# A recommender tower whose feature buffer is turned from sample-by-sample to class-by-class

## The chip, the cores and the metric

One core of a Trainium2 chip. The metric is the device time of the program in microseconds; three runs of the kernel before are given, and one more execution was taken by the hardware profiler.

## The reference

512 samples, one dense vector of 128 numbers and 26 table lookups of 128 numbers each. With the dense vector that makes 27 vectors ("classes") per sample. Cut to what is computed:

```python
e = stack([tbl_n[ids[:, n]] for n in range(26)], axis=1)          # 512 x 26 x 128
combined = concatenate([dense[:, None, :], e], axis=1)            # 512 x 27 x 128
inter = einsum('bfd,bgd->bfg', combined, combined)                # per sample: 27 x 27
z = concatenate([dense, inter[:, upper triangle]], axis=1)        # 128 + 351
h = concatenate([z, dense], axis=1)                               # 607
h = relu(h @ W_top1 + b_top1)                                     # 512
h = relu(h @ W_top2 + b_top2)                                     # 256
y = h @ W_top3                                                    # 512 x 1
```

All inputs are float32. Five tables have 1000 rows, thirteen 1250, seven 12500 and one 125000.

## The kernel before, in words

The work has two parts in time.

**Filling the feature buffer.** `feat` holds the 27 classes of all 512 samples with the 128 numbers of a vector across the partitions. It has 34 slots per sample: slots 27 to 33 repeat classes 0 to 6, so that 32 slots starting at slot 0 and 32 slots starting at slot 2 together meet every pair of classes. Classes come in three ways. The dense vectors are transposed by TensorE. Eight small tables (and a ninth for half of the samples) are loaded whole by SyncE's DMA queue (`load_table`, L185 to L195); ScalarE rounds a table to its high part (`split_hi`, L383), VectorE subtracts to get the low part (L488), VectorE and ScalarE build one-hot matrices (L498; L395 and L401), and TensorE multiplies both parts with them (`hot_products`, L261 and L262) into one of two PSUM buffers that the program calls `h_ps` and `pairs_ps`. The remaining classes are gathered row by row by GpSimd's indirect DMAs (L230, 70 of them, 128 samples each, in the order of sample tiles) and transposed by TensorE (`turn_rows`, L273). Every class ends in a ScalarE copy from PSUM into `feat`: `keep_class` (L407 for the repeated slot, L408) for 512 samples at a time, `keep_rows` (L419 for repeated slots, which no row of the trace names, and L421) for 128 samples of up to four classes.

The order on ScalarE is written out by hand: per table q it makes its one-hots for q+1, splits table q+2, and then copies the product of table q. SyncE loads table q only when the low part of table q-2 is made, because three table buffers go round.

**Four tiles of 128 samples.** For each tile t TensorE runs `gram_products` (L286): 128 products, one per sample, of 32 slots against 32 slots, each put into one of four 32-partition strips of PSUM, so that four consecutive samples use four different strips of the array. VectorE transposes the result (L530) and packs the 351 pairs (L545); TensorE transposes them (L298); layer 1 multiplies the dense class (L309 and L316, moving operand `feat` slot 0) and the pairs (L319); layers 2 and 3 follow (L334, L342). In between, written out in the table `FILL`, TensorE turns and ScalarE keeps the gathered rows of tile t+1. A float32 matmul shows as two MATMUL records in the trace, so a tile's gram has 256 records, and a 128-column product two.

Where `feat` is touched, the free dimensions are (sample, slot): a copy of one class writes single elements 34 elements apart (136 bytes); a gram product reads 32 neighbouring elements for either operand; layer 1 reads 128 elements 34 apart.

Of the kernel before, what the change touches and what calls it, by code (L numbers as in the profile page):

```python
# [13 lines left out]
BATCH, DIM = 512, 128  # L14
TABLES = 26
FEATURES = TABLES + 1
P = 128
# [6 lines left out]
SLOTS = 34  # L24
STAT0, STAT = 2, 32
MOVING = 32
# [54 lines left out]
def dlrm_tower_kernel(nc, dense, ids, hot_ids, tables, w_dense, w_pairs, b1, w2, b2, w3, out):  # L81
# [3 lines left out]
    with ExitStack() as ctx:  # L85
        def sb(name, shape, dt=f32):
            return ctx.enter_context(nc.sbuf_tensor(name, shape, dt))
# [21 lines left out]
        minus_row_no = sb("minus_row_no", [CHUNK, len(counts), most_chunks])  # L109
        dense_sb = sb("dense_sb", [P, TILES, DIM])  # L110
        rows = sb("rows", [P, 2, len(GATHERED), DIM])
        feat = sb("feat", [DIM, BATCH, SLOTS])
        gram = sb("gram", [P, MOVING, STAT])
        pairs = sb("pairs", [P, PAIRS])
        pairs_t = sb("pairs_t", [PAIR_ROWS, PAIR_TILES, P])
# [120 lines left out]
        def _(pe):  # L236
# [39 lines left out]
            def gram_products(t):  # L276
                pe.wait_ge(feat_ready, (t + 1) * NG)
                if t == 0:
                    pe.wait_ge(hot_feat_ready, 1 + len(ONE_HOT))
                if t >= 1:  # L280
                    pe.wait_ge(h1_even, 2 * t)
                    pe.wait_ge(h1_odd, 2 * t)
                for i in range(P // 4):
                    for j in range(4):
                        b = t * P + 32 * j + i
                        last = nc.tensor.matmul(gram_ps[32 * j:32 * j + STAT, i, 0:MOVING],  # L286
                                                feat[:, b, STAT0:STAT0 + STAT], feat[:, b, 0:MOVING],
                                                start=True, stop=True)
                last.then_inc(gram_done, 1)

# [11 lines left out]
            def layer1_dense(t):  # L302
                if t == 0:
                    pe.wait_ge(w1_in, 48)
                    pe.wait_ge(w1x_ready, 1)
                    pe.wait_ge(hot_feat_ready, 1)
                pe.wait_ge(gram_ready, t + 1)
                for m in range(H1C - 1):
                    nc.tensor.matmul(h1_ps[m], w1x[:, m * P:(m + 1) * P], feat[:, t * P:(t + 1) * P, 0],  # L309
                                     start=True, stop=False)  # L310

            def layer1_pairs(t):
                pe.wait_ge(pairs_ready, t + 1)
                for m in range(H1C):
                    if m == H1C - 1:
                        nc.tensor.matmul(h1_ps[m], w1x[:, m * P:(m + 1) * P], feat[:, t * P:(t + 1) * P, 0],  # L316
                                         start=True, stop=False)
                    for n in range(PAIR_TILES):
                        last = nc.tensor.matmul(h1_ps[m], w1p[:, n, m * P:(m + 1) * P], pairs_t[:, n, :],  # L319
                                                start=False, stop=n == PAIR_TILES - 1)  # L320
                    last.then_inc(h1_done, 1)
# [54 lines left out]
        @block.scalar  # L376
        def _(act):
            def split_hi(q, part=0, parts=1):
                first, end = part * chunks(q) // parts, (part + 1) * chunks(q) // parts
                act.wait_ge(table_in[q] if part == 0 else first_table_rest_in, 32)  # L380
                if q >= 3:
                    act.wait_ge(hot_used, chunks_before(q - 2))
                nc.scalar.copy(table_hi[:, q % 3, first:end, :], table[:, q % 3, first:end, :]  # L383
                               ).then_inc(hi_ready, 1)

            def make_hot(q):

                act.wait_ge(hot_ids_in[q], 16)
                if q == 0:
                    act.wait_ge(row_no_ready, 1)  # L390
                for k in range(dve_chunks(q), chunks(q)):
                    n = act_chunks_before(q) + k - dve_chunks(q)
                    if n >= 1:
                        act.wait_ge(act_hot_ready, n)
                    nc.scalar.activation(distance[:, :], hot_ids_sb[:, q, :], ACT.Abs,  # L395
                                         bias=minus_row_no[:, counts.index(chunks(q)), k:k + 1]
                                         ).then_inc(distance_ready, 1)
                    act.wait_ge(distance_ready, n + 1)
                    if n >= ACT_RING:
                        act.wait_ge(hot_used, used_act[n - ACT_RING])  # L400
                    nc.scalar.activation(act_hot[:, n % ACT_RING, :], distance[:, :], ACT.Relu, bias=1.0, scale=-1.0  # L401
                                         ).then_inc(act_hot_ready, 1)

            def keep_class(c, src, lo, hi):

                if c < REPEATED:
                    nc.scalar.copy(feat[:, lo:hi, FEATURES + c], src[:, lo:hi])  # L407
                nc.scalar.copy(feat[:, lo:hi, c], src[:, lo:hi]).then_inc(hot_feat_ready, 1)  # L408

            def keep_rows(t, groups):  # L410
                for g in groups:
                    n = t * NG + g
                    group = gathered_of(t, g)
                    act.wait_ge(rows_turned, n + 1)
                    c0, k = group[0], len(group)
                    own = feat[:, t * P:(t + 1) * P, :]
                    again = min(c0 + k, REPEATED) - c0
                    if again > 0:
                        nc.scalar.copy(own[:, :, FEATURES + c0:FEATURES + c0 + again].rearrange("d b s -> d s b"),  # L419
                                       rows_ps[:, n % 2, 0:again, :])  # L420
                    nc.scalar.copy(own[:, :, c0:c0 + k].rearrange("d b s -> d s b"),  # L421
                                   rows_ps[:, n % 2, 0:k, :]).then_inc(feat_ready, 1)

            def relu1_even(t):
                if t == 0:
                    act.wait_ge(w1_in, 48)
                for m in range(0, H1C, 2):
                    act.wait_ge(h1_done, H1C * t + m + 1)
                    nc.scalar.activation(h1[:, m, :], h1_ps[m], ACT.Relu, bias=b1_sb[:, m:m + 1]).then_inc(h1_even, 1)

            def relu2_even(t):
                if t == 0:
                    act.wait_ge(w2_in, 48)
                act.wait_ge(h2_done, t + 1)
                nc.scalar.activation(h2[:, 0, :], h2_ps[:, 0, 0:P], ACT.Relu, bias=b2_sb[:, 0:1]).then_inc(h2_even, 1)

            def keep_y(t):
                act.wait_ge(y_done, t + 1)
                nc.scalar.copy(y_sb[0:1, t * P:(t + 1) * P], y_ps).then_inc(y_ready, 1)


            split_hi(0, 0, 2)
            split_hi(0, 1, 2)
            make_hot(0)
            split_hi(1)
            for q in range(len(ONE_HOT)):
                if q + 1 < len(ONE_HOT):
                    make_hot(q + 1)
                if q + 2 < len(HOT):
                    split_hi(q + 2)  # L450
                act.wait_ge(hot_used, chunks_before(q + 1))
                if q == 0:
                    act.wait_ge(dense_turned, 1)
                    keep_class(0, dense_ps[:, :, :].rearrange("d t b -> d (t b)"), 0, BATCH)
                if q + 1 < len(ONE_HOT):
                    keep_class(1 + q, hot_ps[q % 2], 0, BATCH)
                else:
                    keep_class(1 + q, hot_ps[q % 2], 0, P)
                    keep_rows(1, [0])
                    keep_class(1 + q, hot_ps[q % 2], P, BATCH)  # L460
                keep_rows(0, FIRST_FILL[q])
            for t in range(TILES):
                before_pairs, after_pairs, after_layer1 = FILL[t]
                if t == TILES - 1:
                    relu2_even(t - 1)
                if t >= 1:
                    keep_y(t - 1)
                keep_rows(t + 1, before_pairs)
                if t == 0:
                    q = len(HOT) - 1  # L470
                    make_hot(q)
                    act.wait_ge(hot_used, chunks_before(q + 1))
                    keep_class(LATE_CLASS, hot_ps[q % 2], LATE_FROM, BATCH)
                keep_rows(t + 1, after_pairs)
                relu1_even(t)
                keep_rows(t + 1, after_layer1)
                if t != TILES - 2:
                    relu2_even(t)
            keep_y(TILES - 1)
# [112 lines left out]
```

## Time and profile before

| what | value |
|---|---|
| median of three runs | 125.4 us (124.86 to 126.2) |
| span of the profiled execution | 124.5 us |
| its own time, beside the span | not listed apart from the runs; the span is 0.9 us under the median |
| busy: TensorE, weight loads, VectorE, ScalarE, GpSimd | 94.9, 80.3, 53.5, 66.2, 76.9 us |
| DMA moved | 14.31 MB |

Times in all rows are microseconds from the start of the span unless marked ns. PE is TensorE's matmul, PEld its weight load, DVE VectorE, ACT ScalarE, POOL GpSimd, SP SyncE (a q after the name is its instruction sequencer). "issue" is time in which an engine waited for nothing that the profile shows.

### The profile page before, as it was taken

What the parts mean: (1) busy time and instruction counts of PE and PEld (TensorE: products, weight loads), DVE (VectorE), ACT (ScalarE), POOL (GpSimd) and SP (SyncE); (2) the same over time, 40 slices, a digit from 0 to 9 for tenths busy, and PEclk for the clock granted to TensorE, in tenths of its full rate; (3) what the DMA queues carried; (4) which work ended last, traced back from release to release, by engine and by line L of the source; (5) the groups of instructions that cost most, each with busy time, mean ns of one, the idle gap of its engine ahead of it and who ended that gap; (6) DMA issues with size and microseconds to landing.
All of it is one profiled execution on the core that took longest, in us unless ns stands there. A gap on an engine that the chain in (4) does not pass through costs nothing.

```text
span 124.5 us, 3394 instructions
## 1 busy us (share of the span) xinstructions
PE 94.9 (76%) x1478; PEld 80.3 (65%) x1478; DVE 53.5 (43%) x116; ACT 66.2 (53%) x89; POOL 76.9 (62%) x77
## 2 busy tenths in 40 slices
PE   0009628908999898929994999969999799839992
PEld 0008417706888685817774999858997689739790
DVE  2048048193967799467059612105211612006211
ACT  4025070499999999799992255307721562301111
POOL 2888878787988778888788878787878720000000
PEclk9999995897799999995899999999999999985999
DMA  2899968558688699995431212121212110000000
GB/s 45 193 237 227 222 150 232 151 176 213 170 221 231 165 264 229 244 220 140 126 105 28 63 47 63 47 63 47 63 47 63 47 47 0 5 0 5 0 0 1
DMA packets 7618, 14.31 MB, mean 115 GB/s; under 512 B 2477, under 2 KB 3501, under 8 KB 7604
## 3 DMA queue, kind: packets, MB, share of 16 engines
q1 hardware_dynamic: 5364, 9.51, 30.3%
q0 software_dynamic: 2240, 4.59, 14.8%
q8 instruction: 11, 0.18, 0.6%
q14 instruction: 3, 0.02, 0.1%
HBM read 14.10 MB, written 0.00 MB: 113 GB/s over the span
## 4 chain that ended last, share of the span: by engine, by line
PE 39%; DMA 25%; ACT 16%; issue 10%; SPq 5%; DVE 3%; ACTq 0%
DMA table<-tbl 25%; PE gram_ps L286 11%; PE h_ps L334 6%; PE gram_ps L319 4%; ACT feat L408 4%; ACT feat L407 4%; PE rows_ps L273 3%; SPq L195 3%; PE gram_ps L309 3%; PE dense_ps L319 3%; ACT distance L395 2%; ACT feat L421 2%; PE pairs_ps L319 2%; ACT table_hi L383 2%; PE dense_ps L309 2%
## 5 line engine op out<-in xcount | busy, mean ns | idle before, releaser
L230 POOL DMA_INDIRECT rows<-tbl,ids_sb x70 | 76.2, 1088 | 22.7 <-issue 20.4
L498 DVE TENSOR_SCALAR hot<-hot_ids_sb,row_no 125x512 fp32r<-125x512 int32 (+1 forms) x68 | 27.0, 467 | 5.3 <-DMA hot_ids_sb<-hot_ids 5.3
L261 PE MATMUL h_ps<-hot,table_hi 125*128 125x512 f32 (+1 forms) x38 | 16.0, 429 | 13.3 <-DVE table_lo L488 9.2
L421 ACT COPY feat<-rows_ps 128x512 f32<-128x512 f32 (+2 forms) x20 | 19.8, 1047 | 7.5 <-PE rows_ps L273 7.4
L488 DVE TENSOR_TENSOR table_lo<-table,table_hi 125x1024 fp32r<-125x1024 f32 (+2 forms) x10 | 12.2, 1225 | 17.2 <-ACT table_hi L383 17.2
L383 ACT CAST table_hi<-table 125x1024 fp32r<-125x1024 f32 (+2 forms) x10 | 10.4, 1040 | 17.1 <-DMA table<-tbl 17.1
L261 PEld LDWEIGHTS h_ps<-hot,table_hi 125*128 125x128 f32 x38 | 8.3, 218 | 15.4 <-DVE table_lo L488 9.2
L286 PE MATMUL gram_ps<-feat 128*32 128x32 f32 x1024 | 13.1, 201 | 6.1 <-issue 4.8
L261 PE MATMUL pairs_ps<-hot,table_hi 125*128 125x512 f32 x30 | 14.1, 469 | 3.7 <-ACT feat L408 2.9
L286 PEld LDWEIGHTS gram_ps<-feat 128*32 128x32 f32 x1024 | 11.1, 111 | 8.3 <-issue 6.9
L262 PE MATMUL h_ps<-hot,table_lo 125*128 125x512 f32 (+1 forms) x38 | 15.2, 410 | 0.0
L262 PE MATMUL pairs_ps<-hot,table_lo 125*128 125x512 f32 x30 | 13.6, 453 | 0.0
L530 DVE STREAM_TRANSPOSE gram<-gram_ps 128x1024 f32<-128x1024 f32 x4 | 5.0, 1247 | 15.0 <-PE gram_ps L286 15.0
L273 PE MATMUL rows_ps<-ident,rows 128*128 128x128 f32 x70 | 10.2, 274 | 0.7 <-issue 0.7
L261 PEld LDWEIGHTS pairs_ps<-hot,table_hi 125*128 125x128 f32 x30 | 6.9, 229 | 5.8 <-ACT feat L408 3.4
L273 PEld LDWEIGHTS rows_ps<-ident,rows 128*128 128x128 f32 x70 | 8.2, 141 | 2.0 <-issue 1.3
L262 PEld LDWEIGHTS h_ps<-hot,table_lo 125*128 125x128 f32 x38 | 8.3, 219 | 1.4
L334 PE MATMUL h_ps<-h,w_sb 128*128 128x128 f32 x64 | 9.0, 296 | 0.0
L395 ACT ACTIVATE distance<-hot_ids_sb,minus_row_no 125x512 f32<-125x512 int32 x12 | 8.7, 721 | 0.1
L334 PEld LDWEIGHTS h_ps<-h,w_sb 128*128 128x128 f32 x64 | 8.4, 209 | 0.1
L408 ACT COPY feat<-h_ps 128x512 f32<-128x512 f32 (+1 forms) x5 | 5.5, 1094 | 4.6 <-PE h_ps L262 4.6
L401 ACT ACTIVATE act_hot<-distance 125x512 fp32r<-125x512 f32 x12 | 7.6, 632 | 0.4
(52 smaller groups left out, 103.0 us busy)
## 6 DMA issues: line engine op xcount, KB each, us to landing
hot_ids_sb<-hot_ids SPq DMA_DIRECT2D x9, 250.0 KB
table<-tbl SPq DMA_DIRECT2D x4, 560.0 KB
table<-tbl SPq DMA_DIRECT2D x4, 448.0 KB
rows<-tbl,ids_sb POOLq DMA_INDIRECT x70, 6.3
w1p<-w_pairs SPq DMA_DIRECT2D x1, 702.0 KB
w1d<-w_dense SPq DMA_DIRECT2D x1, 512.0 KB
w_sb<-w SPq DMA_DIRECT2D x1, 512.0 KB
table<-tbl SPq DMA_DIRECT2D x2, 224.0 KB
```

Of the source, the lines that this page charges most:

```text
L230: nc.gpsimd.indirect_dma_start(rows[:, t % 2, c - GATHER0, :], None, tables[f - 1], bass.IndirectOffsetOnAxis(ap=ids_sb[:, t, f - 1:f], ax ...
L261: nc.tensor.matmul(rows_t, table_hi[:, q % 3, k, :], moving, start=k == 0, stop=False)
L262: nc.tensor.matmul(rows_t, table_lo[:, q % 2, k, :], moving, start=False, stop=k == chunks(q) - 1).then_inc(hot_used, 1)
L273: last = nc.tensor.transpose(rows_ps[:, n % 2, s, :], rows[:, t % 2, c - GATHER0, :], ident[:, :])
L286: last = nc.tensor.matmul(gram_ps[32 * j:32 * j + STAT, i, 0:MOVING], feat[:, b, STAT0:STAT0 + STAT], feat[:, b, 0:MOVING], start=True, st ...
L319: last = nc.tensor.matmul(h1_ps[m], w1p[:, n, m * P:(m + 1) * P], pairs_t[:, n, :], start=False, stop=n == PAIR_TILES - 1)
L334: last = nc.tensor.matmul(h2_ps[:, m, 0:P], w2_sb[:, k, m * P:(m + 1) * P], h1[:, k, :], start=k == 0, stop=k == H1C - 1)
L383: nc.scalar.copy(table_hi[:, q % 3, first:end, :], table[:, q % 3, first:end, :]).then_inc(hi_ready, 1)
L395: nc.scalar.activation(distance[:, :], hot_ids_sb[:, q, :], ACT.Abs, bias=minus_row_no[:, counts.index(chunks(q)), k:k + 1]).then_inc(dist ...
L421: nc.scalar.copy(own[:, :, c0:c0 + k].rearrange("d b s -> d s b"), rows_ps[:, n % 2, 0:k, :]).then_inc(feat_ready, 1)
L488: nc.vector.tensor_tensor(table_lo[:, q % 2, first:end, :], table[:, q % 3, first:end, :], table_hi[:, q % 3, first:end, :], ALU.subtract) ...
L498: nc.vector.tensor_scalar(hot[:, n % HOT_RING, samples(q)], hot_ids_sb[:, q, samples(q)], row_no[:, counts.index(chunks(q)), k:k + 1], Non ...
```

## The change: the two free dimensions of the feature buffer change places

`feat` becomes (slot, sample), and every access is rewritten for that. A class of 512 samples is then 2048 contiguous bytes; neighbouring slots of one sample lie 512 elements (2048 bytes) apart. No instruction is added, removed or moved on any engine: each engine's list is the same before and after, and only the steps inside operands on `feat` differ.

```diff
-        feat = sb("feat", [DIM, BATCH, SLOTS])
+        feat = sb("feat", [DIM, SLOTS, BATCH])
...
                         last = nc.tensor.matmul(gram_ps[32 * j:32 * j + STAT, i, 0:MOVING],
-                                                feat[:, b, STAT0:STAT0 + STAT], feat[:, b, 0:MOVING],
+                                                feat[:, STAT0:STAT0 + STAT, b], feat[:, 0:MOVING, b],
                                                 start=True, stop=True)
...
-                    nc.tensor.matmul(h1_ps[m], w1x[:, m * P:(m + 1) * P], feat[:, t * P:(t + 1) * P, 0],
+                    nc.tensor.matmul(h1_ps[m], w1x[:, m * P:(m + 1) * P], feat[:, 0, t * P:(t + 1) * P],
                                      start=True, stop=False)
...
                 if c < REPEATED:
-                    nc.scalar.copy(feat[:, lo:hi, FEATURES + c], src[:, lo:hi])
-                nc.scalar.copy(feat[:, lo:hi, c], src[:, lo:hi]).then_inc(hot_feat_ready, 1)
+                    nc.scalar.copy(feat[:, FEATURES + c, lo:hi], src[:, lo:hi])
+                nc.scalar.copy(feat[:, c, lo:hi], src[:, lo:hi]).then_inc(hot_feat_ready, 1)
...
-                    own = feat[:, t * P:(t + 1) * P, :]
+                    own = feat[:, :, t * P:(t + 1) * P]
...
-                    nc.scalar.copy(own[:, :, c0:c0 + k].rearrange("d b s -> d s b"),
+                    nc.scalar.copy(own[:, c0:c0 + k, :],
                                    rows_ps[:, n % 2, 0:k, :]).then_inc(feat_ready, 1)
```

## Rows read from the trace of the kernel before

**Rows 1.** Stretches: busy us (count) of PE, PEld, DVE, ACT, POOL, granted clock, DMA.

```profile
24.00:37.00 13.00, 9.42 (x39) 7.43 (x38) 9.27 (x18) 12.94 (x16) 10.56 (x9) 0.87 0.73 195
37.00:53.00 16.00, 14.93 (x69) 11.84 (x68) 12.45 (x26) 15.26 (x19) 12.95 (x11) 1.00 0.87 224
53.00:63.00 10.00, 7.53 (x28) 5.62 (x27) 4.27 (x8) 9.80 (x14) 7.86 (x8) 0.83 0.63 161
93.30:106.90 13.60, 12.02 (x320) 10.49 (x320) 3.49 (x8) 6.08 (x9) 5.51 (x6) 1.00 0.14 36
```

**Rows 2.** Chain that ended last: start, duration, what (records in it).

```profile
37.65 15.03 DMA table<-tbl
...
63.07 0.79 PE gram_ps L286 x52
...
68.03 0.32 PE h_ps L261
...
78.93 0.59 PE gram_ps L286 x46
...
83.97 1.26 DVE gram L530
...
93.28 1.21 PE gram_ps L286 x79
...
96.91 0.40 PE h_ps L342 x4
...
99.19 0.48 PE dense_ps L309 x2
99.67 0.97 PE gram_ps L309 x4
...
102.56 1.34 PE gram_ps L319 x12
103.90 0.49 PE pairs_ps L316 x2
...
105.53 1.37 ACT feat L421 x2
106.90 0.04 issue
106.95 1.88 PE gram_ps L286 x135
108.83 2.19 issue
111.02 0.91 PE gram_ps L286 x57
111.92 2.01 PE h_ps L334 x8
```

**Rows 3.** ScalarE in order of time: start, duration, instruction [idle before].

```profile
9.22 0.63 ACT L383 CAST table_hi<-table 125x512 fp32r<-125x512 f32 x1 [0.82 <-DMA table<-tbl]
9.75 0.72 ACT L395 ACTIVATE distance<-hot_ids_sb,minus_row_no 125x512 f32<-125x512 int32 x1
...
26.28 1.20 ACT L407 COPY feat<-h_ps 128x512 f32<-128x512 f32 x1
27.26 1.20 ACT L408 COPY feat<-h_ps 128x512 f32<-128x512 f32 x1
```

**Rows 4.** The last whole table: cast, low part, and TensorE's first product.

```profile
54.00 1.49 DVE L488 TENSOR_TENSOR table_lo<-table,table_hi 125x1280 fp32r<-125x1280 f32 x1 [2.86 <-ACT table_hi L383]
...
56.06 0.50 PE L261 MATMUL pairs_ps<-hot,table_hi 125*128 125x512 f32 x1 [2.39 <-ACT feat L408]
```

**Rows 5.** Line 286 in the stretch of the last gram: busy PE, PEld (records).

```profile
106.90:112.00 5.10, 2.79 (x256) 2.54 (x256) 0.92 0.02 3
```

**Rows 6.** The last two gathers (tile rows, 99 to 104 us): ns minimum/median/maximum.

```profile
L230 POOL DMA_INDIRECT rows<-tbl,ids_sb x2: 941/942/944, 98.1 to 99.4; - x2
...
DMA to landing us min/median/max: 3.5/3.5/3.5
```

More of the change, by code:

```diff
@@ L315, in layer1_pairs @@
                     if m == H1C - 1:
-                        nc.tensor.matmul(h1_ps[m], w1x[:, m * P:(m + 1) * P], feat[:, t * P:(t + 1) * P, 0],
+                        nc.tensor.matmul(h1_ps[m], w1x[:, m * P:(m + 1) * P], feat[:, 0, t * P:(t + 1) * P],
                                          start=True, stop=False)
@@ L415, in keep_rows @@
                     c0, k = group[0], len(group)
-                    own = feat[:, t * P:(t + 1) * P, :]
+                    own = feat[:, :, t * P:(t + 1) * P]
                     again = min(c0 + k, REPEATED) - c0
                     if again > 0:
-                        nc.scalar.copy(own[:, :, FEATURES + c0:FEATURES + c0 + again].rearrange("d b s -> d s b"),
+                        nc.scalar.copy(own[:, FEATURES + c0:FEATURES + c0 + again, :],
                                        rows_ps[:, n % 2, 0:again, :])
-                    nc.scalar.copy(own[:, :, c0:c0 + k].rearrange("d b s -> d s b"),
+                    nc.scalar.copy(own[:, c0:c0 + k, :],
                                    rows_ps[:, n % 2, 0:k, :]).then_inc(feat_ready, 1)
```

## Prediction

> **What bounds the kernel now.** I read the table of stretches first [rows 1]. Until 63 us ScalarE is the full engine: 12.94 of 13 us between 24 and 37, 15.26 of 16 up to 53, 9.80 of 10 up to 63. It is not alone there: the DMA share is 0.73, then 0.87, and TensorE is busy 14.93 of 16. From 63 us on TensorE leads and ScalarE has room (6.08 of 13.60). The chain of waits [rows 2] says the same in its order: a table transfer that ends at 52.7, then, from 63.07, TensorE almost without a break through four tiles, with ScalarE in it once more at 105.53, where the last gathered rows are copied before the last gram. Third, the gathers [rows 6]: the last one is issued at 99.4 and lands 3.5 later, at 102.9. With a turn (estimated 0.3) and the copy of one class (1.37 for two copies less 0.98 for the larger one, 0.39) the last gram cannot start before about 103.6, however early everything else is. It starts at 106.95. So early work can give at most 3.35 us to the end unless the gathers themselves get quicker, and no gather is touched.
>
> **The change, part by part.** The order of instructions stays; only strides change, in three places.
>
> *ScalarE's copies, from a 136-byte step to neighbouring elements.* In time order [rows 3] a strided copy of 512 takes 1.20 us and the next one starts 0.98 after it; a cast of 512 neighbouring elements takes 0.63 and the next instruction starts 0.53 after it. Each 512-copy should give back 0.45. A PSUM source might hold it up more than the cast's SBUF source; no row shows that, so the bounds are 0 and 0.45, and I take 0.45, since the cast is the same engine and the same count. This opens ScalarE in the first 63 us, but what is late next decides. The last whole table's transfer was issued at 37.65 and landed at 52.68 [rows 2], 15 us for less than a megabyte, so it stood in a queue. Its low part ends at 54.00 + 1.49 = 55.49, and TensorE's product starts at 56.06, held by a ScalarE copy [rows 4]. Relieving that copy alone gives 0.55. Earlier requests could fill the DMA better: if 24 to 37 ran at 0.87 instead of 0.73, its 13 us would take 10.9, 2.1 less. The 2.39 us idle of TensorE [rows 4] stands in a stretch with a granted clock of 0.83 [rows 1]; keeping the clock at full would give up to 0.17 x 10 = 1.7 us. So phase one gains 0.55 at least and 4.4 at most; I take 0.55 + 2.1 = 2.7.
>
> *Layer 1's dense class, from a 136-byte step to neighbouring elements.* At the same granted clock of 1.00 [rows 1] strided records of 128 columns go at 0.97/4 = 243 ns (L309), contiguous ones at 1.34/12 = 112 ns (L319) [rows 2]. Per tile 0.48 + 0.97 + 0.49 = 1.94 us for eight records become 8 x 0.112 = 0.90. That is 1.04 us less in each of four tiles, on the path: 3.1 before the last gram, 1.0 after it.
>
> *The gram, from neighbouring elements to a 2048-byte step, for both operands.* This is the price. Today 256 records keep TensorE busy for 2.79 us [rows 5], 11 ns each, 44 for the four that use the four strips. Around them lie pauses of "issue", 2.19 in the last tile [rows 2], so a gram lasts 4.96, 5.04, 3.63 and 4.97 us in the four tiles (from 63.07, 78.93, 93.28 and 106.95 to 68.03, 83.97, 96.91 and 111.92). No row shows a strided weight load, nor four strided streams in different strips. One strided moving stream is shown: 243/128 = 1.9 ns an element (L309), so 32 elements take 61 ns. If the four strips read beside each other, four records take 61 ns in place of 44, and a gram 64 x 0.061 + 0.2 of lead-in = 4.1 us of TensorE. If they wait for one another, four records take 4 x 61 = 243 ns and a gram 15.8 us. Between them, two at a time: 122 ns, 8.0 us. I take the first, since in the trace four records of 32 go in 44 ns while one record of 128 contiguous columns, as many elements, takes 112: today the strips do run beside each other.
>
> The pauses are the second unknown. If they stay, each gram pays 4.1 - 2.8 = +1.3; if they are hidden under slower execution the gram ends at 4.1 instead of 5.0, -0.9. Nothing tells the two apart, so I take the middle, +0.2 a tile.
>
> The Trainium skill has a rule against this change: in "SBUF — State Buffer", Specifications (TRN2), cache lines are 16 bytes and an access needs two hits on a line for full rate. The trace agrees where it can: 1.9 against 0.9 ns an element at L309 and L319. By that rule alone every gram read goes to the slow rate, which is the 61 ns above, and layer 1 and the copies leave it. Whether four slow streams share one path is told in "TensorE: Matmul & The Clock Gate", Part 2: the array has nine buses, each with its own SBUF read interface, and fourfold column tiling takes eight of them. By that the streams stay apart and the sum is the 4.1; no run here shows it for strided reads.
>
> *The sum.* The last gram's start, without the gathers: 106.95 - 2.7 - 3.1 - 0.45 (one 512-copy at 105.53) = 100.7, plus three grams at +0.2, 101.3. The gathers hold it at 103.6, so it starts there, and it would for any phase-one gain above 0.4. What follows today lasts 124.5 - 106.95 = 17.55; it loses 1.04 and pays 0.2: 16.7. The span comes to 120.3. The profiled span is 0.9 below the runs' median of 125.4, so I expect **121.2 us**. With the pauses staying (+1.3 each): 100.7 + 3.9 = 104.6, then 17.8, 122.4, a time of 123.3. With the pauses hidden: 103.6 + 15.6 = 119.2, a time of 120.1; gathers one microsecond quicker would make that 119. This case's own range is 119 to 123.5.
>
> **Rivals.**
>
> *The strips' strided reads wait for one another; slower.* Place: L286, four times on the path. Two at a time, 8.0 us a gram: with pauses hidden the grams grow by 3.0, 3.0, 4.4 and 3.0, and the span is 100.7 + 10.4 + 16.5 + 3.0 = 130.6; with pauses kept, 5.2 each, 138.0. One at a time, 15.8 us, pauses hidden: 10.8, 10.8, 12.2 and 10.8, span 161.8. As times 131.5 to 138.9, and 162.7. Against it: today's 44 ns. For it: both operands become strided, eight streams at once, all at the same 2048-byte step, and the rows show one at most. The break-even: 100.7 + 3D + 16.5 + D = 124.5 gives D = 1.8 a gram, so four records in about 70 ns with pauses kept, or about 103 with pauses hidden. Beyond that the change loses.
>
> *The gain is not collected.* DMA holds phase one (its share was already 0.87 [rows 1]), only 0.55 is gained, and the grams pay +1.3 each: 106.95 - 0.55 - 3.1 - 0.45 + 3.9 = 106.75, then 17.8, span 124.6, time 125.5. For it: 15.03 us of queueing for that table [rows 2]. Against it: DMA had room in 24 to 37.
>
> **How the numbers follow.** The forecast has a chance of 0.50; strips that wait 0.42, of which 0.27 for about two at a time and 0.15 for nearly one at a time; no gain 0.08. Runs of this kernel tell about 1% from no change, 124.1 to 126.7. The forecast lies below 124.1 except for a tail: 0.46 of its 0.50 is faster, 0.04 the same. The second rival is 0.05 the same and 0.03 slower, the first is slower throughout. So faster 0.46, same 0.09, slower 0.45. The range runs from 118.5 (quicker gathers, hidden pauses) to 140 (two strips at a time, pauses kept); it leaves out the serial strips, 0.15, and a little at the low end. The forecast's own range is 119 to 123.5.
>
> **What would show it.** Right: L407, L408 and L421 copies of 512 near 0.63 us; L309 and L316 records at a spacing of 112 ns; the last gram starting near 103.6, held by the last gathers; L286's busy time in a gram near 4 us. Wrong: L286 busy 8 us or more a gram, with LDWEIGHTS or MATMUL spaced over 25 ns; then each tile is longer by several microseconds, gathers no longer matter and the whole gain of phase one is lost in the first tile. If copies stay at 1.2 us, the source and not the destination set them. What would make the forecast wrong without any of this is a weight load that, read with a step, cannot be hidden behind the product before it in its own strip: 61 + 61 ns for four records, the price of two at a time.

## The result and the profile after

The change made the kernel slower: 135.1 us (median of 4) against 125.8, a ratio of 1.082 (95% interval 1.073 to 1.091). I had forecast 121.2 with a range of 118.5 to 140; the time lies in the range, on the wrong side of no change.

The profiled span is 132.6 us, 8.1 more than the 124.5 before. First the page of the changed kernel, costliest groups (line, engine, operation, names, count | busy us, mean ns | idle before).

```profile
L230 POOL DMA_INDIRECT rows<-tbl,ids_sb x70 | 84.4, 1205 | 23.1 <-issue 20.7
L286 PE MATMUL gram_ps<-feat 128*32 128x32 f32 x1024 | 30.5, 318 | 0.0
L286 PEld LDWEIGHTS gram_ps<-feat 128*32 128x32 f32 x1024 | 29.9, 227 | 0.6 <-issue 0.2
...
L524 DVE TENSOR_TENSOR w1x<-w1d 128x512 f32<-128x512 f32 x1 | 7.1, 7059 | 5.0 <-DMA b_sb<-b 5.0
```

The four grams together now hold TensorE for 30.5 us, 7.6 each. Before, they held it for 3.13, 3.73, 3.44 and 2.79 us, 13.1 together; the last is the one in [rows 5], and L286 in the third is (busy PE, PEld with records; clock; DMA)

```profile
93.00:98.00 5.00, 3.44 (x256) 2.88 (x256) 1.00 0.23 59
```

The last line of the page above is the surprise: adding two 128x512 arrays on VectorE, which has nothing to do with `feat`, took 7.06 us. The instructions in order of time show where it stands.

The changed kernel between 22 and 76 us, engines ACT, POOL, DVE and PE apart (start, duration, instruction, [idle before]):

```profile
22.76 0.58 ACT L407 COPY feat<-dense_ps 128x512 f32<-128x512 f32 x1
23.24 0.59 ACT L408 COPY feat<-dense_ps 128x512 f32<-128x512 f32 x1
...
61.97 6.41 ACT L421 COPY feat<-rows_ps 128x512 f32<-128x512 f32 x1 [0.17 <-PE rows_ps L273]
66.31 3.32 ACT L408 COPY feat<-pairs_ps 128x384 f32<-128x384 f32 x1
...
63.94 8.66 POOL L230 DMA_INDIRECT rows<-tbl,ids_sb  x1 [0.30 <-issue]
...
62.40 7.06 DVE L524 TENSOR_TENSOR w1x<-w1d 128x512 f32<-128x512 f32 x1 [4.98 <-DMA b_sb<-b]
68.20 2.58 DVE L488 TENSOR_TENSOR table_lo<-table,table_hi 125x1280 fp32r<-125x1280 f32 x1
...
71.18 0.36 PE L261 MATMUL h_ps<-hot,table_hi 125*128 125x256 f32 x1 [1.62 <-DVE hot L498]
...
72.53 0.41 PE L262 MATMUL h_ps<-hot,table_lo 125*128 125x256 f32 x1
```

The same three kinds of instruction beside the first gram of the kernel before:

```profile
62.96 1.14 ACT L421 COPY feat<-rows_ps 128x512 f32<-128x512 f32 x1
63.29 0.94 POOL L230 DMA_INDIRECT rows<-tbl,ids_sb  x1 [0.30 <-issue]
64.54 2.09 POOL L230 DMA_INDIRECT rows<-tbl,ids_sb  x1 [0.30 <-issue]
63.72 0.69 DVE L524 TENSOR_TENSOR w1x<-w1d 128x512 f32<-128x512 f32 x1 [5.45 <-DMA b_sb<-b]
```

The copies became short, 0.58 us every 0.48, as forecast. But while the first gram runs (its records start at 61.9 and end at 69.6), ScalarE's next copy takes 6.41 instead of the 0.6 of the others, a gather on GpSimd 8.66 instead of 0.94 to 2.1, and VectorE's addition 7.06 instead of 0.69. VectorE's later work is then late, and TensorE, done with the gram at 69.6, waits 1.62 us for a one-hot. Soon after this wait its granted clock falls (0.50 between 72.5 and 75, the lower of its two levels of 1.2 and 2.4 GHz), and the same 256-column product takes 0.41 instead of 0.28 us. Beside the later grams the effect is weaker: L435 takes 2.76 us and L506 3.60 beside the second, where they took 0.37 and 0.35 before, and L435 takes 1.00 beside the third.

The stretches from one gram's start to the next (busy of PE, PEld, DVE, ACT, POOL; granted clock; DMA) in the changed kernel:

```profile
61.90:82.50 20.60, 18.98 (x342) 18.73 (x341) 13.94 (x18) 11.95 (x11) 17.55 (x11) 0.92 0.15 40
82.50:98.40 15.90, 15.63 (x329) 15.16 (x328) 6.75 (x8) 6.16 (x9) 12.24 (x13) 1.00 0.20 50
98.40:113.80 15.40, 15.19 (x321) 14.37 (x320) 4.13 (x8) 4.41 (x9) 8.42 (x8) 1.00 0.15 39
113.80:132.60 18.80, 16.08 (x325) 14.72 (x323) 3.76 (x9) 1.98 (x6) 0.00 (x0) 1.00 0.01 2
```

The grams before start at 63.07, 78.93, 93.28 and 106.95 [rows 2], so the same stretches were 15.9, 14.3, 13.7 and 17.6. The sum of the 8.1 us: the first gram starts 1.1 earlier, then +4.7, +1.6, +1.7 and +1.2. Over half of the loss is the first tile. The start of the first gram is the least certain of these terms: all runs below have the same instructions before it, and it starts between 60.2 and 63.6 in them.

Layer 1 did what was said. The chain of the changed kernel (start, duration, what) in the last tiles:

```profile
98.50 7.47 PE gram_ps L286 x177
105.97 0.44 PE h_ps L342 x4
106.41 1.03 PE rows_ps L273 x8
107.44 0.46 PE dense_ps L309 x2
107.90 0.45 PE gram_ps L309 x4
...
111.60 0.22 PE pairs_ps L316 x2
...
113.93 7.56 PE gram_ps L286 x183
```

Four L309 records take 0.45 where they took 0.97, and no "issue" stands inside a gram any more.

### The profile page after: what moved, and what is told of

It is laid out like the page before. It is cut to its first block, busy times and chain, and to the rows that moved or that the text cites. A ratio compares the mean times of both kernels' runs of the same rounds, so it can differ in the third digit from the quotient of the medians.

```text
span 132.6 us, 3394 instructions
## 1 busy us (share of the span) xinstructions
PE 109.6 (83%) x1478; PEld 97.2 (73%) x1478; DVE 63.4 (48%) x116; ACT 59.9 (45%) x89; POOL 85.1 (64%) x77
## 4 chain that ended last, share of the span: by engine, by line
PE 42%; DMA 36%; DVE 7%; SPq 6%; issue 5%; ACT 2%; DVEq 0%
DMA table<-tbl 21%; PE gram_ps L286 17%; DMA b_sb<-b 15%; PE h_ps L334 5%; PE gram_ps L319 4%; DVE table_lo L488 4%; SPq L195 3%; PE rows_ps L273 3%; PE dense_ps L319 2%; PE pairs_ps L319 2%; DVE gram L530 2%; ACT table_hi L383 2%; PE h_ps L261 2%; PE dense_ps L309 1%; PE h_ps L262 1%
## 5 line engine op out<-in xcount | busy, mean ns | idle before, releaser
L230 POOL DMA_INDIRECT rows<-tbl,ids_sb x70 | 84.4, 1205 | 23.1 <-issue 20.7
L286 PE MATMUL gram_ps<-feat 128*32 128x32 f32 x1024 | 30.5, 318 | 0.0
L286 PEld LDWEIGHTS gram_ps<-feat 128*32 128x32 f32 x1024 | 29.9, 227 | 0.6 <-issue 0.2
L488 DVE TENSOR_TENSOR table_lo<-table,table_hi 125x1024 fp32r<-125x1024 f32 (+2 forms) x10 | 13.3, 1334 | 16.9 <-ACT table_hi L383 16.9
L383 ACT CAST table_hi<-table 125x1024 fp32r<-125x1024 f32 (+2 forms) x10 | 10.4, 1044 | 23.8 <-DMA table<-tbl 23.8
L261 PE MATMUL pairs_ps<-hot,table_hi 125*128 125x512 f32 x30 | 15.1, 502 | 6.7 <-DVE hot L498 6.7
L421 ACT COPY feat<-rows_ps 128x512 f32<-128x512 f32 (+2 forms) x20 | 16.0, 829 | 7.1 <-PE rows_ps L273 7.1
L262 PE MATMUL pairs_ps<-hot,table_lo 125*128 125x512 f32 x30 | 14.3, 476 | 0.0
L435 ACT ACTIVATE h<-h_ps,b_sb 128x128 f32<-128x128 f32 x4 | 4.5, 1124 | 13.9 <-PE h_ps L334 13.9
L524 DVE TENSOR_TENSOR w1x<-w1d 128x512 f32<-128x512 f32 x1 | 7.1, 7059 | 5.0 <-DMA b_sb<-b 5.0
L262 PEld LDWEIGHTS pairs_ps<-hot,table_lo 125*128 125x128 f32 x30 | 7.4, 246 | 1.6
L334 PE MATMUL h_ps<-h,w_sb 128*128 128x128 f32 x64 | 8.1, 277 | 0.0
```

The source lines that it names most:

```text
L230: nc.gpsimd.indirect_dma_start(rows[:, t % 2, c - GATHER0, :], None, tables[f - 1], bass.IndirectOffsetOnAxis(ap=ids_sb[:, t, f - 1:f], ax ...
L261: nc.tensor.matmul(rows_t, table_hi[:, q % 3, k, :], moving, start=k == 0, stop=False)
L262: nc.tensor.matmul(rows_t, table_lo[:, q % 2, k, :], moving, start=False, stop=k == chunks(q) - 1).then_inc(hot_used, 1)
L334: last = nc.tensor.matmul(h2_ps[:, m, 0:P], w2_sb[:, k, m * P:(m + 1) * P], h1[:, k, :], start=k == 0, stop=k == H1C - 1)
L421: nc.scalar.copy(own[:, c0:c0 + k, :], rows_ps[:, n % 2, 0:k, :]).then_inc(feat_ready, 1)
L488: nc.vector.tensor_tensor(table_lo[:, q % 2, first:end, :], table[:, q % 3, first:end, :], table_hi[:, q % 3, first:end, :], ALU.subtract) ...
```

## The experiments

The theories after the result were three. A: the 2048-byte step sends all reads to one part of the memory. B: any step beyond a line of 16 bytes costs the same when eight streams share a memory. C: in a strip the stepped weight load is not hidden behind the stepped product, 61 + 61 ns for four records, 7.8 us a gram, close to the measured one. Only A is cured by another row length.

**Rows of 516 samples** (2064 bytes).

```diff
-        feat = sb("feat", [DIM, SLOTS, BATCH])
+        feat = sb("feat", [DIM, SLOTS, BATCH + 4])
```

> The changed kernel with each class row 516 samples long, so that neighbouring slots lie 2064 bytes apart instead of 2048; nothing else differs. Theory A (the power-of-two step puts all reads of a gram on one part of the memory): the gram's 7.4 us fall to the 4.1 us worked out from one strided stream, the long instructions beside the first gram (L524 7.06 us, L421 6.41 us, one gather 8.66 us) return to 0.7, 0.6 and 1 us, and the time is 120 to 124 us. Theory B (any step beyond a line costs the same, because the eight strided streams share what a partition's memory can serve): gram 7.4 us, the long instructions stay, time 135 us. Theory C (within a strip the weight load is not hidden behind the product, 61 + 61 ns for four records): gram 7.4 to 8.0 us as well.

The span is 120.4 us against 132.6. L286 in the third gram, by windows (busy PE, PEld with records; clock; DMA), of the changed kernel:

```profile
98.00:107.00 9.00, 7.62 (x256) 7.45 (x256) 1.00 0.18 47
```

and of the kernel with 516-sample rows:

```profile
91.00:97.00 6.00, 4.49 (x256) 4.33 (x256) 1.00 0.21 51
```

The instructions that had been held up, with 516-sample rows; first by groups:

```profile
L524 DVE TENSOR_TENSOR w1x<-w1d 128x512 f32<-128x512 f32 x1 | 0.7, 693 | 6.1 <-DMA b_sb<-b 6.1
```

then in order of time:

```profile
61.85 0.59 ACT L421 COPY feat<-rows_ps 128x512 f32<-128x512 f32 x1 [0.17 <-PE rows_ps L273]
62.33 0.49 ACT L408 COPY feat<-pairs_ps 128x384 f32<-128x384 f32 x1
```

Sixteen bytes more a row take 3 us off each gram (18.5 us for the four in place of 30.5) and everything off the neighbours, as the instructions of other engines beside a gram are called from here on. Theory A stands; B and C, which gave 7.4 and 135 us, fall. The gram at 4.5 us of TensorE is within 0.4 of the 4.1 that the prediction had worked out for strips reading beside each other.

**Rows of 528 samples** (2112 bytes).

```diff
+        feat = sb("feat", [DIM, SLOTS, BATCH + 16])
```

> As the 516-sample rows, with rows of 528 samples (2112 bytes, 33 times 64). Theory A says that how much is cured depends on the step: anything between 4.1 and 7.4 us a gram, equal to the 516 case if a 64-byte shift spreads the reads as well as a 16-byte one. Theories B and C: 7.4 us a gram, 135 us.

Between the two, as theory A allows: the third gram holds TensorE 5.46 us, no neighbour is held up, the span is 123.8.

**Only one operand stepped.** The first edit reads the weights from neighbouring elements, the second the moving operand; each leaves the other at 2048 bytes.

```diff
-    feat[:, STAT0:STAT0 + STAT, b], feat[:, 0:MOVING, b],
+    feat[:, STAT0, 32 * ((4 * i + j) % 16):][:, 0:STAT], feat[:, 0:MOVING, b],            # first
+    feat[:, STAT0:STAT0 + STAT, b], feat[:, 0, 32 * ((4 * i + j) % 16):][:, 0:MOVING],    # second
```

> The changed kernel with the gram's stationary operand read from 32 neighbouring elements of one class row (other numbers than the gram needs), the moving operand still 2048 bytes apart. Theory C: a strip needs 61 ns for the product and at most 27 for the load, so 64 x 0.088 = 5.6 us a gram. Theories A and B: half the strided reads are gone; with four streams instead of eight at the same total rate a gram takes 3.7 to 4.6 us, and the instructions that were held up beside it are held up less.

> The mirror image: the gram's moving operand read from 32 neighbouring elements of one class row (other numbers than the gram needs), the stationary operand 2048 bytes apart. If loads and products cost alike, the same as with the weights near, 3.7 to 4.6 us a gram by theories A and B and 5.6 by theory C; if only one of the two operands is the trouble, this or the other run returns to 2.8 us of TensorE a gram.

With the weights near:

```profile
90.00:96.50 6.50, 5.05 (x256) 4.84 (x256) 1.00 0.22 56
```

With the moving operand near:

```profile
90.00:96.00 6.00, 5.02 (x256) 4.91 (x256) 1.00 0.24 60
```

Both are about 5.0 us, above the 3.7 to 4.6 expected by A and below the 5.6 of C; neither operand alone is the trouble. Against the 3.27 us of the third gram with both operands near (below), one stepped operand costs 1.8 us and both cost 4.4, more than twice as much. Why one costs as much as 1.8 stays open. L524 takes 0.71 and 0.72 us in them: the neighbours suffer only when both operands are stepped. Their spans are 120.7 and 120.5.

**Rows of 516 samples, timed.** The same edit as above, in six executions.

> The 516-sample rows again, for an interval: this is the version that may beat both kernels. If the 4.2 us gram and the gathers set the end as in the single trace, the span is 119 to 121 and the time 2 to 4% below the kernel before. If the gain in that trace was the luck of one chip, within 1% of it.

Ratio to the kernel before 0.982, interval 0.971 to 0.992: 1.8% less time, just short of the expected 2 to 4%, and by the interval anything from 0.8 to 2.9%. This version is a little faster than the kernel before, and faster than the changed one by about 9% if the two ratios are divided (0.982 / 1.082 = 0.907).

**The first tile alone near.** Tile 0's gram reads neighbouring elements for both operands, the others keep the step.

```diff
+    feat[:, STAT0, 32 * ((4 * i + j) % 16):][:, 0:STAT] if t == 0 else feat[:, STAT0:STAT0 + STAT, b],
+    feat[:, 0, 32 * ((4 * i + j) % 16):][:, 0:MOVING] if t == 0 else feat[:, 0:MOVING, b],
```

> The changed kernel with 2048-byte rows; only the first tile's gram reads neighbouring elements for both operands (other numbers than it needs), the other three keep the 2048-byte step. Theory S (in the first gram the stepped reads hold up ScalarE, VectorE and GpSimd, and what they were doing is late afterwards): the first tile, from its gram's start to the next, falls from 20.6 us to about 15, L524 and L421 return to 0.7 and 0.6 us, and the span to about 127. Theory G (only the gram's own length counts): the first tile falls by 2.5, span about 130.

It is theory S: L524 (L525 in this run) is back at 0.69 us and L421 (L422) at 0.59. The span is 126.6, 6.0 less than the changed kernel's. The chain of this run (an added line shifts later line numbers by one) has the products 0.12 us apart again and tile 1's gram at 76.86, 14.6 after the first:

```profile
62.25 0.62 PE gram_ps L286 x40
...
67.03 0.32 PE h_ps L261
67.34 0.11 PE h_ps L262
...
76.86 3.17 PE gram_ps L286 x78
```

The first tile is 6.0 us shorter than in the changed kernel (20.6 to 14.6). The gram itself accounts for 2.8 of them: the next product starts 4.8 after it begins, where the changed kernel's gram took 7.6. The other 3.2 are what the gram did to its neighbours: 1.6 of waiting for a one-hot, 1.3 in the products behind it, most of which ran at the lower clock there and all at 1.00 here, and 0.3 in the rest of the tile. The other three grams still hold TensorE 7.3 to 7.7 us each.

**All four near**: the rest of the change by itself.

```diff
+    feat[:, STAT0, 32 * ((4 * i + j) % 16):][:, 0:STAT], feat[:, 0, 32 * ((4 * i + j) % 16):][:, 0:MOVING],
```

> The changed kernel with all four grams reading neighbouring elements for both operands (other numbers than they need): the rest of the change alone. By the prediction's own steps: phase one 0.5 to 4.4 us shorter, layer 1 shorter by 1.0 a tile, the last gram held by the last gathers at about 103.6, span 119 to 121. If the gathers do not hold it, 116 to 118.

Span 120.0: within the expected 119 to 121, but not for the reason given. The chain of this run near its last gram:

```profile
95.87 0.81 PE rows_ps L273 x6
96.68 1.00 issue
97.68 0.38 PE rows_ps L273 x2
...
102.87 0.55 PE rows_ps L273 x5
103.42 0.89 PE h_ps L334 x8
104.31 1.69 PE gram_ps L286 x110
```

The last gather was issued at 96.3 and landed 2.5 later, at 98.8, while the gram started at 104.3, straight behind TensorE's own work. The gathers did not hold it: the 70 of them took 72.8 us in all, where they took 76.2 before. In other runs they took longer. With the moving operand near the last one was issued at 99.95 and landed at 102.48, and the chain runs from it through a turn and layer 2 to the last gram at 103.8, about where the prediction had put it.

L286 in the third gram, where the pauses are shortest:

```profile
91.00:96.00 5.00, 3.27 (x256) 2.73 (x256) 1.00 0.21 58
```

The grams are short again, but with the pauses back the span is hardly shorter than the 120.4 of the 516-sample rows.

**Rows of 544, 520 and 514 samples** (2176, 2080 and 2056 bytes), each one number in the same line.

```diff
+        feat = sb("feat", [DIM, SLOTS, BATCH + 32])      # then + 8, then + 2
```

> Rows of 544 samples, 2176 bytes or 136 lines of 16 bytes. If memory is spread over 8 parts line by line, this step is as bad as 2048: 7.4 us a gram, the other engines held up, 135 us. If over 16 or more, it lies between the 2048 and the 2112 step: 5.2 to 7.4 us. If what counted was only being a power of two, 4.2 us.

> Rows of 520 samples, 2080 bytes or 130 lines of 16 bytes. Theory of eight parts taken line by line (128 bytes round): this step visits four of the eight, so a gram lies between the 4.25 us of the 2064-byte step (eight parts) and the 5.2 of the 2112-byte step (two), nearer to 4.25, and no engine is held up; span 120 to 123. A theory in which only steps that are multiples of 64 bytes hurt: 4.25 us.

> Rows of 514 samples, 2056 bytes, half a 16-byte line more than 2048. If the parts are 16 bytes wide, neighbouring elements of a read fall twice into the same part before moving on: 4.25 to 5.2 us a gram. If they are 8 bytes wide (sixteen of them in the same 128 bytes), 4.25 us or less.

The 544-sample rows are nearly as bad as 512: 133.2 us against 134.4 to 135.5, a gather of 9.31 us, and for L286 in its third gram

```profile
97.00:105.50 8.50, 7.71 (x256) 7.59 (x256) 1.00 0.18 50
```

so it is not the power of two. A longer row can also move whatever lies behind `feat` in memory; these rows move it furthest and cure nothing, so the cure is the step. With 520-sample rows

```profile
90.00:95.50 5.50, 4.74 (x256) 4.62 (x256) 1.00 0.20 54
```

and with 514

```profile
92.00:97.00 5.00, 4.51 (x256) 4.39 (x256) 1.00 0.21 56
```

In multiples of 16 bytes:

| step, bytes | in 16 bytes | lines visited of 8 | third gram, TensorE us | neighbours held up |
|---|---|---|---|---|
| 2048 | 128 | 1 | 7.62 | yes |
| 2176 | 136 | 1 | 7.71 | yes |
| 2112 | 132 | 2 | 5.46 | no |
| 2080 | 130 | 4 | 4.74 | no |
| 2064 | 129 | 8 | 4.49 | no |
| 2056 | 128.5 | 8 | 4.51 | no |

The order fits a memory spread over eight parts, 16 bytes each, round every 128 bytes. Four parts of 32 bytes would make 2064 no better than 2080, and it is better in each of the four grams (4.66, 4.68, 4.49 and 4.62 us against 5.02, 4.97, 4.74 and 5.00), though each step has a single trace here. 514 samples came out as 516, which doesn't tell parts of 16 bytes from parts of 8. That the parts are such a thing in the hardware is inferred from these six steps, not seen.

## Why the prediction was wrong, point by point

- **What bounds the kernel.** Right in outline: DMA and ScalarE first, then TensorE. The floor of 103.6 by the gathers was not fixed: no gather was changed, and yet the last one was issued between 96.3 and 100.3 in the runs with short grams. It held the last gram in one of them (moving operand near, 103.8); with all grams near it landed at 98.8, and the last gram, at 104.3, followed TensorE's own work. That the forecast's 120.3 comes close to the span of 120.4 with 516-sample rows is partly luck: its start of the last gram was near for another reason.
- **Copies.** Right: 0.48 us apart, the 0.45 saved each plus a little.
- **Phase one.** Mis-sized, as far as single traces tell: 2.7 forecast, 1.1 measured (61.9 against 63.07). In the ten other runs, which have the same instructions before the first gram, it starts between 60.2 and 63.6, which would be a gain between 2.9 and -0.5; the forecast lies near the top of that. In both the changed kernel and the one with 516-sample rows ScalarE's idle time for the tables rose from 17.1 to 23.8 and 23.9 us: what the copies gave back went into waiting for DMA. That was the mechanism of the rival by which the gain is not collected.
- **Layer 1.** Right in kind: 0.46 + 0.45 + 0.22 = 1.13 us a tile in the chain from 1.94, so 0.8 saved and not 1.04. Four records go at 0.45 / 4 = 112 ns; the first two still take 0.46, nearly what they took before.
- **The gram: the step that failed.** "I take the first", strips reading beside each other, 4.1 us: it measured 7.6. The price of a stepped stream was right, and strips do read beside each other; with a step that visits all eight lines the gram takes 4.5. L309's 136-byte step is of that kind by the reading of the table, since it moves on by 8 bytes in every 128. What I left out is where the step leads: I priced a 2048-byte step by L309's 136-byte one and named the common step only as a point for the rival. The rival's price for two at a time, 8.0 us, was near, by another mechanism.
- **The pauses.** Neither kept nor in the middle in the changed kernel: slower execution hid them all. With 516-sample rows they came back in three of four grams.
- **What no case had.** The gram's reads hold up ScalarE and VectorE. I had taken the engines' instructions beside a gram as fixed; it cost 3.2 us in the first tile. With that, with 1.6 us less from phase one, 0.9 more around the span and grams of 7.6 in place of 8.0 (4 x 0.4), the rival's 131.5 becomes 131.5 + 3.2 + 1.6 + 0.9 - 1.6 = 135.6; measured, 135.1. This sum leaves out two terms that nearly cancel: layer 1 gave back 0.8 a tile and not 1.04 (0.9 more), and two waits before the last gram are gone from the chain, an "issue" of 0.69 at 98.12 and the rest of the copy at 105.53 (1.6 less).
- **The gather.** That the gram holds up GpSimd as well is not shown. In the kernel before, without stepped reads in the gram, all eight gathers of more than 1.4 us overlap an L488 of VectorE: the one of 2.09 us at 64.54, for instance, an L488 from 64.33 to 65.81. The gather of 8.66 us runs beside L524 and L488, both themselves held up, and ends at 72.6, after the gram (69.6) and after L488 (70.8). Beside the later grams no gather takes more than 1.63. So VectorE may be what held it.
- **The two rules.** The Trainium skill, "SBUF — State Buffer", Specifications (TRN2), puts a penalty on each cross to a new 16-byte line. The runs show 4.5 to 7.7 us for steps that all leave the line at each element, so here the penalty depends on the step. The Trainium skill, "TensorE: Matmul & The Clock Gate", Part 2, has separate read interfaces for the strips. That agrees with 4.5 us at 2064 bytes, and does not give the 7.6 at 2048. The Trainium skill, "SBUF — State Buffer", Who interferes with whom, also says that TensorE and ScalarE never wait on anyone. The ScalarE copy of 6.41 us speaks against it.
- **Around the span.** I added 0.9 us. Runs that list both have about 1.8 (134.42 for a span of 132.6), so the span of 120.3 would have meant 122.1. The version with 516-sample rows measured 122.75 (median of six).

## What to carry to other kernels

When a layout is turned, look at the step in bytes that each reader gets, not only at whether it is contiguous: here a row length that is a multiple of 128 bytes cost 12 us over a 120 us span, and 16 bytes of padding a row gave them back. A slow read on one engine can show as long instructions on other engines that touch different data; when an instruction far from the change is ten times its usual length, look at what runs beside it before explaining it by itself. A forecast that prices an access by a row with another step should carry a rival for the step.

## What the runs showed of the hardware that was not expected

- Thirty-two reads 2048 or 2176 bytes apart, for weights and moving operand in four strips, held TensorE 7.6 to 7.7 us for 256 records; 2064 or 2056 bytes apart, 4.5.
- Only with both operands at such a step did other engines stall: beside the first gram a ScalarE copy took 6.41 us instead of 0.6 and a VectorE addition 7.06 instead of 0.7, ending about when the gram did. A GpSimd gather took 8.66 instead of 0.94 to 2.1 (9.31 with 2176 bytes) and ended 3 us later; whether the gram or VectorE held it is not shown. With one operand at 2048 bytes nothing stalled beside the gram, although it still took 5.0 us.
